# Selecting the first factors from both halves of x in one matmul, with W's first tile in a transfer of its own and VectorE's builds in the head at other units

**Trace summary.** One profiled execution on the slowest core, in us unless ns is written; L12 is line 12 of the kernel. 1 busy time (PEld: TensorE's weight loads), 2 busy tenths in 40 slices (PEclk: granted clock), 3 DMA queues, 4 the chain that ended last, 5 costly groups with the idle time before them and its releaser, 6 DMA issues.

```text
span 874.8 us, 10621 instructions
## 1 busy us (share of the span) xinstructions
PE 858.7 (98%) x3742; PEld 704.5 (81%) x3742; DVE 752.5 (86%) x923; ACT 323.0 (37%) x376; POOL 5.6 (1%) x23
## 2 busy tenths in 40 slices
PE   9999899999999999999999999999999999999996
PEld 6778687878888788888888888888888888787885
DVE  5998998999898989889988898898988958687796
ACT  3433234334343334333333333333344524242431
POOL 2000000000000000000000000000000000000000
PEclk9999999999999999999999999999999999999999
DMA  9969311414364565653919439174281362818501
GB/s 266 284 206 312 90 73 36 157 48 157 115 196 155 178 227 174 235 151 125 308 60 320 137 113 320 53 256 131 97 321 47 97 194 67 247 59 265 140 1 48
DMA packets 78141, 141.40 MB, mean 162 GB/s; under 512 B 9321, under 2 KB 9577, under 8 KB 78089
## 3 DMA queue, kind: packets, MB, share of 16 engines
q1 hardware_dynamic: 65833, 117.86, 42.3%
q10 hardware_dynamic: 12256, 22.88, 7.7%
HBM read 126.09 MB, written 14.61 MB: 161 GB/s over the span
## 4 chain that ended last, share of the span: by engine, by line
PE 85%; DVE 10%; issue 3%; DMA 1%; ACT 0%; DVEq 0%; ACTq 0%
PE psum L1020 28%; PE psum L1022 28%; PE psum L1021 28%; DVE acc L934 5%; DVE w_lo L907 3%; DVE a_lo L900 1%; DVE w_raw L924 1%; DMA w_raw<-w 1%; PE psum L1040 1%; DVE prod L879 0%; PE psum L1045 0%; ACT w_hi L833 0%; DVE sums L892 0%; DVE sums L890 0%; DVE sums L889 0%
## 5 line engine op out<-in xcount | busy, mean ns | idle before, releaser
L1020 PE MATMUL psum<-w_hi,a_hi 128*128 128x512 f32 x1234 | 481.7, 390 | 7.0 <-DVE w_lo L907 4.1
L1021 PE MATMUL psum<-w_lo,a_hi 128*128 128x512 f32 x1234 | 480.2, 389 | 0.0
L1022 PE MATMUL psum<-w_hi,a_lo 128*128 128x512 f32 x1234 | 480.2, 389 | 0.0
L833 ACT CAST w_hi<-w_raw 128x1024 fp32r<-128x1024 f32 (+1 forms) x328 | 286.0, 890 | 486.2 <-DVE w_raw L924 208.4
L907 DVE TENSOR_TENSOR w_lo<-w_raw,w_hi 128x1024 fp32r<-128x1024 f32 (+1 forms) x328 | 328.4, 1018 | 38.8 <-ACT w_hi L833 37.5
L1020 PEld LDWEIGHTS psum<-w_hi,a_hi 128*128 128x128 f32 x1234 | 231.6, 188 | 61.0 <-DVE w_lo L907 9.6
L1022 PEld LDWEIGHTS psum<-w_hi,a_lo 128*128 128x128 f32 x1234 | 231.6, 188 | 48.3
L1021 PEld LDWEIGHTS psum<-w_lo,a_hi 128*128 128x128 f32 x1234 | 231.7, 188 | 47.4
L934 DVE SCALAR_TENSOR_TENSOR acc<-psum,scale,acc 128x512 f32<-128x512 f32 x296 | 206.9, 747 | 65.7 <-PE psum L1022 65.4
L924 DVE TENSOR_TENSOR w_raw<-w_raw 128x1024 f32<-128x1024 f32 (+1 forms) x136 | 155.4, 1143 | 3.2 <-DMA w_raw<-w 2.8
L879 DVE TENSOR_TENSOR prod<-left,right 128x512 f32<-128x512 f32 (+1 forms) x50 | 34.3, 685 | 0.0
(11 more groups left out here) (47 smaller groups left out, 70.9 us busy)
## 6 DMA issues: line engine op xcount, KB each, us to landing
w_raw<-w SPq DMA_DIRECT2D x16, 1536.0 KB, 9.4
w_raw<-w SPq DMA_DIRECT2D x12, 1024.0 KB, 6.2
w_raw<-w SPq DMA_DIRECT2D x14, 768.0 KB, 5.0
w_raw<-w SPq DMA_DIRECT2D x8, 1280.0 KB, 7.2
w_raw<-w SPq DMA_DIRECT2D x18, 512.0 KB, 6.9
q_list<-prod ACTq DMA_DIRECT2D x35, 256.0 KB, 3.3
left<-q_list SPq DMA_DIRECT2D x9, 512.0 KB, 9.3
p_list<-prod ACTq DMA_DIRECT2D x16, 256.0 KB, 6.1
```

The costliest lines, as they stand in the source:

```text
L833: nc.scalar.copy(w_hi[0:rows, unit.ring:unit.ring + unit.width, :], w_raw[0:rows, unit.raw:unit.raw + unit.width, :]).then_inc(hi_ready, 1)
L1020: nc.tensor.matmul(psum[:, bank, :], hi, wh, start=start, stop=False, skip_group_check=True)
L1021: nc.tensor.matmul(psum[:, bank, :], hi, wl, start=False, stop=False, skip_group_check=True)
L1022: return nc.tensor.matmul(psum[:, bank, :], lo, wh, start=False, stop=stop, skip_group_check=True)
```

**Old kernel.**

| | before |
| --- | --- |
| median of 3 runs | 878.67 us (876.68 to 880.71) |
| profiled execution, its own time | 876.86 us |
| its span in the trace | 874.8 us |
| PE busy | 858.7 us, 98% |
| DVE busy | 752.5 us, 86% |
| ACT busy | 323.0 us, 37% |
| HBM traffic over the span | 161 GB/s |

**Computes.**

```python
pairs, trips = combinations(range(64), 2), combinations(range(64), 3)
pw = x[:, pairs[:, 0]] * x[:, pairs[:, 1]]                       # x: (512, 64) float32
tp = x[:, trips[:, 0]] * x[:, trips[:, 1]] * x[:, trips[:, 2]]
feats = concatenate([x, pw, tp], axis=1)                         # 64 + 2016 + 41664 columns
h = feats @ W + b                                                # W: (43744, 512) float32
hn = (h - mean(h)) * rsqrt(var(h) + 1e-5) * gamma + beta         # mean and variance of each row
return relu(hn)
```

**Change tried.**

`x_t` now holds x transposed twice, one copy below the other, in 128 rows, and `sel` likewise. The lower half of x becomes the remainder and the upper half stays the rounded part, so one matmul over 128 rows gives what two over 64 rows gave. `sel` comes in two transfers and is rounded in two steps. Seven matmuls on ones stand ahead of the selection and three more between its two parts. The first tile of W that is used has its own transfer, ahead of the other tile of its load. For the first two units ACT copies the selected factor ahead of rounding W, DVE makes `w_lo` between `a_hi` and `a_lo`, and PE runs its four matmuls on `w_hi` before it waits for `w_lo`. The order and the units of the builds, multiplications and sums in the head differ.

```diff
--- before.py
+++ after.py
@@ -88,19 +88,20 @@
 
 
 
+
 SELECTED = 2
 
-WARM = 8
+WARM, WARM_MORE = 7, 3
 
 
 def selections():
     import numpy as np
-    sel = np.zeros((D, SELECTED * 2 * P), np.float32)
+    sel = np.zeros((2 * D, SELECTED * 2 * P), np.float32)
     for f in range(SELECTED):
         for p0, rows, j, k in pair_runs(PT - 1 - f):
             for r in range(rows):
-                sel[j, f * 2 * P + p0 + r] = 1.0
-                sel[k + r, f * 2 * P + P + p0 + r] = 1.0
+                sel[[j, D + j], f * 2 * P + p0 + r] = 1.0
+                sel[[k + r, D + k + r], f * 2 * P + P + p0 + r] = 1.0
     return sel
 
 
@@ -397,18 +398,18 @@
 CHUNK_ORDER = [1, 2, 8, 7, 3, 4, 5, 6]
 TILE_ORDER = [e for c in CHUNK_ORDER for e in ((2 * c, 2 * c - 1) if c > CHUNKS else (2 * c - 1, 2 * c))]
 S_ORDER = [c for c in CHUNK_ORDER if c <= CHUNKS]
-BUILDS = [("first", 1), ("first", 2), ("K", 2), ("S", 1), ("T", PT), ("T", PT - 1), ("S", 2), ("T", PT - 2), ("T", PT - 3),
-          ("K", 3), ("S", 3), ("K", 4), ("K", 5), ("S", 4), ("S", 5), ("K", 6), ("S", 6)]
+BUILDS = [("first", 1), ("first", 2), ("S", 1), ("K", 2), ("T", PT), ("T", PT - 1), ("S", 2), ("T", PT - 2), ("T", PT - 3),
+          ("K", 3), ("S", 3), ("K", 4), ("S", 4), ("K", 5), ("S", 5), ("K", 6), ("S", 6)]
 BUILDS += [("two", n) for n in range(TWOS)]
 BUILT = {b: n + 1 for n, b in enumerate(BUILDS)}
 
-BUILD_AT = {("K", 2): 8, ("S", 1): 9,
-            ("T", PT): 12, ("T", PT - 1): 13, ("S", 2): 13, ("T", PT - 2): 15, ("T", PT - 3): 16,
-            ("K", 3): 22, ("S", 3): 24, ("K", 4): 25, ("K", 5): 28, ("S", 4): 29,
+BUILD_AT = {("S", 1): 6, ("K", 2): 7,
+            ("T", PT): 10, ("T", PT - 1): 11, ("S", 2): 11, ("T", PT - 2): 13, ("T", PT - 3): 14,
+            ("K", 3): 17, ("S", 3): 20, ("K", 4): 21, ("S", 4): 25, ("K", 5): 26,
             ("S", 5): 33, ("K", 6): PAIR_FIRST[1] + 4, ("S", 6): PAIR_FIRST[2] + 6}
 
-PROD_AT = {2: 3, 3: 5, 4: 8, 5: 9, 6: 11, 7: 12, 8: 17, 9: 18, 10: 20, 11: 21, 12: 23, 13: 24, 14: 27, 15: 28}
-SUMS_AT = {5: 1, 10: 2, 20: 3, 26: 4, 30: 5, PAIR_FIRST[1] + 8: 6}
+PROD_AT = {2: 3, 3: 4, 4: 7, 5: 8, 6: 9, 7: 10, 8: 14, 9: 15, 10: 18, 11: 19, 12: 22, 13: 23, 14: 29, 15: 31}
+SUMS_AT = {3: 1, 8: 2, 18: 3, 23: 4, 30: 5, PAIR_FIRST[1] + 8: 6}
 
 FIRST_PACK, LAST_PACK = PAIR_FIRST[4] + 6, PAIR_FIRST[BIG - 1]
 PACK_TIME = {}
@@ -477,11 +478,12 @@
 
         x_in = sem("x_in")
         acc_in = sem("acc_in")
-        start_in = [sem("start_in_x"), sem("start_in_sel")]
+        start_in = [sem(f"start_in{n}") for n in range(1 + SELECTED)]
         selected = sem("selected")
         warm_set = sem("warm_set")
         warm_ready = sem("warm_ready")
         sel_ready = sem("sel_ready")
+        first_w = sem("first_w")
         x_split = sem("x_split")
         factor_copied = sem("factor_copied")
         first_prod = sem("first_prod")
@@ -579,9 +581,10 @@
             return [(hi, lo, sums[:] if kind == "S" else halves(prod_two(n)))]
 
 
-        bias, x_at, sel_at = w_raw[:, RAW - 1, :], w_raw[0:D, CHUNKS - 1, :], w_raw[0:D, 2 * CHUNKS - 1, :]
-
-        sel_hi, x_hi, x_lo, warm = w_hi[0:D, RING - 2, :], w_hi[0:D, RING - 1, :], w_lo[0:D, RING - 1, :], w_lo[:, RING - 2, :]
+        bias, x_at, sel_at = w_raw[:, RAW - 1, :], w_raw[:, CHUNKS - 1, :], w_raw[:, 2 * CHUNKS - 1, :]
+
+        sel_hi, x_halves, warm = w_hi[:, RING - 2, :], w_hi[:, RING - 1, :], w_lo[:, RING - 2, :]
+        sel_parts = [slice(f * 2 * P, (f + 1) * 2 * P) for f in range(SELECTED)]
         first_places = {CHUNKS - 1, 2 * CHUNKS - 1}
 
         def result(m):
@@ -706,7 +709,7 @@
             for n, at in enumerate(LOADS):
                 if len(HEAD) <= n and at.pack < 0:
                     later_loads.setdefault(max(q for q, first in enumerate(PAIR_FIRST) if first <= at.first), []).append(n)
-            sp.dma_start(x_at, x_t).then_inc(start_in[0], 16)
+            sp.dma_start(x_at, x_t[:, :]).then_inc(start_in[0], 16)
             gather(2)
             sp.dma_start(scale[:, :, 0:D], x.rearrange("(m p) d -> p m d", p=P)).then_inc(x_in, 16)
             sp.dma_start(bias, b.to_broadcast([P, OUT])).then_inc(acc_in, 16)
@@ -803,15 +806,26 @@
                 src = w[row:row + at.n * P, :].rearrange("(t p) o -> p t o", p=P)
                 act.dma_start(w_raw[:, at.slots[0]:at.slots[-1] + 1, :], src).then_inc(w_landed[at.kind], 16)
 
-            act.dma_start(sel_at, sel).then_inc(start_in[1], 16)
-            load_head(0)
-            act.wait_ge(start_in[1], 16)
-            nc.scalar.copy(sel_hi, sel_at).then_inc(sel_ready, 1)
+            for n, k in enumerate(sel_parts):
+                act.dma_start(sel_at[:, k], sel[:, k]).then_inc(start_in[1 + n], 16)
+
+            at = LOADS[0]
+            row = w_row(at.group, at.e) + (at.n - 1) * P
+            act.dma_start(w_raw[:, at.slots[-1], :], w[row:row + P, :]).then_inc(first_w, 16)
+            row = w_row(at.group, at.e)
+            act.dma_start(w_raw[:, at.slots[0]:at.slots[-1], :],
+                          w[row:row + (at.n - 1) * P, :].rearrange("(t p) o -> p t o", p=P)).then_inc(w_landed[at.kind], 16)
+            for n, k in enumerate(sel_parts):
+                act.wait_ge(start_in[1 + n], 16)
+                nc.scalar.copy(sel_hi[:, k], sel_at[:, k]).then_inc(sel_ready, 1)
             load_head(1)
             head = 2
             for u, unit in enumerate(UNITS):
                 for kind, n in BUILDS_BEFORE.get(u + ACT_LEAD, []) if u + ACT_LEAD < N_UNITS else []:
                     build_hi(kind, n)
+                if u < SELECTED:
+                    act.wait_ge(selected, u + 1)
+                    nc.scalar.copy(right[:, u, :], psum[:, SELECT_BANK + 2 * u + 1, :]).then_inc(factor_copied, 1)
                 while u > 1 and head < len(HEAD) and LOADS[head].after_lo <= max(u - 1, 0):
                     load_head(head)
                     head += 1
@@ -828,13 +842,12 @@
                     act.wait_ge(w_used, unit.ring_free)
                 if unit.t:
                     act.wait_ge(t_ready, unit.t)
+                elif u == 0:
+                    act.wait_ge(first_w, 16)
                 else:
                     act.wait_ge(w_landed[LOADS[unit.load].kind], landed(unit.load))
                 nc.scalar.copy(w_hi[0:rows, unit.ring:unit.ring + unit.width, :],
                                w_raw[0:rows, unit.raw:unit.raw + unit.width, :]).then_inc(hi_ready, 1)
-                if u < SELECTED:
-                    act.wait_ge(selected, u + 1)
-                    nc.scalar.copy(right[:, u, :], psum[:, SELECT_BANK + 2 * u + 1, :]).then_inc(factor_copied, 1)
             for m in range(BT):
                 act.wait_ge(veps_ready, m + 1)
                 nc.scalar.activation(small[:, m, 1:2], small[:, m, 0:1], ACT.Sqrt).then_inc(root_ready, 1)
@@ -860,6 +873,8 @@
                 hi, lo = tile_place(f + 1)
                 src = to.rearrange("p (v b) -> p v b", v=2)
                 nc.vector.tensor_copy(hi, src).then_inc(first_hi, 1)
+
+                split_lo(f)
                 dve.wait_ge(first_hi, f + 1)
                 nc.vector.tensor_tensor(lo, src, hi.bitcast(F32), ALU.subtract).then_inc(a_ready, 1)
 
@@ -940,9 +955,10 @@
             dve.wait_ge(warm_set, 1)
             nc.vector.tensor_copy(warm, sums[:, 0:2, :].rearrange("p a b -> p (a b)")).then_inc(warm_ready, 1)
             dve.wait_ge(start_in[0], 16)
-            nc.vector.tensor_copy(x_hi, x_at).then_inc(x_split, 1)
+            nc.vector.tensor_copy(x_halves, x_at).then_inc(x_split, 1)
             dve.wait_ge(x_split, 1)
-            nc.vector.tensor_tensor(x_lo, x_at, x_hi.bitcast(F32), ALU.subtract).then_inc(x_split, 1)
+            lower = x_halves[D:2 * D, :]
+            nc.vector.tensor_tensor(lower, x_at[D:2 * D, :], lower.bitcast(F32), ALU.subtract).then_inc(x_split, 1)
 
             done = 0
             for u, unit in enumerate(UNITS):
@@ -952,9 +968,10 @@
                     sums_of(SUMS_AT[u])
                 for kind, n in BUILDS_BEFORE.get(u, []):
                     build_lo(kind, n)
-                split_lo(u)
                 if u < SELECTED:
                     build_first(u)
+                else:
+                    split_lo(u)
                 while own and max(ADDS[own[0]].unit - ADD_LEAD, ADDS[own[0]].lo - 1) <= u:
                     add(own.pop(0))
                 if u == 3:
@@ -1001,18 +1018,19 @@
         @block.tensor
         def _(pe):
             pe.wait_ge(warm_ready, 1)
-            for _ in range(WARM):
-                nc.tensor.matmul(psum[:, SELECT_BANK + 3, :], warm[:, 0:P], warm, start=True, stop=True)
-            pe.wait_ge(sel_ready, 1)
-            pe.wait_ge(x_split, 1)
+            def keep_warm(n):
+                for _ in range(n):
+                    nc.tensor.matmul(psum[:, SELECT_BANK + BT - 1, :], warm[:, 0:P], warm, start=True, stop=True)
+
+            keep_warm(WARM)
+            pe.wait_ge(x_split, 2)
```

(24 more changed lines are left out.)

**After the run.** About level: a run takes 0.3% more time than it did.

The changed kernel takes 880.27 us (median of 11 runs, 878.76 to 882.0) against 877.65 us before (11 runs, 875.51 to 880.71): a ratio of 1.003, 95% interval 1.0019 to 1.004. It is slower by 0.3%. The profiled execution took 878.76 us, the shortest of the eleven, and its span is 876.9 us; before they were 876.86 and 874.8.

The account below looks back on a forecast made before the run. TensorE, busy for nearly the whole span, was taken as the bound. Gains of 1.3 us (start), 1.2 us (pace) and 1.8 us (idle), 4.3 us in all, off 878.67 us gave 874.4 us, range 870.8 to 878.2.

Parts of the forecast that it names:

- The first real matmul 1.3 us earlier: At TensorE's start: a halved selection and earlier copy bring the first real matmul from 9.66 to about 8.3 us.
- 1.2 us from the pace of TensorE, as half of 2.4: First real unit: three more matmuls on ones bring the fast pace forward, 0.2 us per matmul, half of 2.4 us counted.
- 1.8 us of idle time removed by moving builds to other units: Head: of 4.0 us of TensorE idle time, where VectorE is late with drains and builds, 1.8 us goes.
- The hole ahead of the first drain: On VectorE, a wait of 3.21 us before its first drain, into which the first sums were to move.
- The warning about gathered rows: Head: with DMA full around 16 to 20 us, earlier builds may find rows late, so VectorE and then TensorE stand.
- That nothing behind the head swallows or gives back time: Behind the head, TensorE has no idle time to swallow a gain, so the 4.3 us won should stay.
- The way to the other side: Head: moved builds delay drains, some 3 us more idle than the start gives back, 881.5 us; slower by over 0.5%: 0.05.

**Why the prediction was wrong.**

The main cause of the slower kernel is the moved builds, multiplications and sums in the head. With them put back to their old units, and the new start kept, the kernel took 874.62 us; with them moved, 880.27 us. They cost 5.65 us (5.4 us counted by each kernel's ratio to the kernel before in its own session); the new start alone wins 2.6 us. The forecast also set out from 878.67 us, where the kernel before took 877.65 us over eleven executions, so its base was 1.0 us too high.

- **The first real matmul 1.3 us earlier: right, a little small.** It came 1.6 us earlier, at 8.05 us instead of 9.66. The doubled x landed later (VectorE's first step on it at 3.76 us, before 3.39), and this did not matter.
- **1.2 us from the pace of TensorE, as half of 2.4: the size was wrong, and so was its reason.** The first unit took 2.86 us instead of 4.96, 2.1 us won. Start and pace together put TensorE 3.75 us ahead when the fourth unit began, where 2.5 us had been counted. The prediction gave this to the three added matmuls on ones; without them, the new start took 874.65 us, no different. What brought the pace forward stayed open.
- **1.8 us of idle time removed by moving builds to other units: this step failed, and with it the sum.** It took an earlier unit for a better one. TensorE's waits in the head went from 4.3 us to 8.6 us, all for `w_lo`, the remainder of a tile of W, which stands in VectorE's one queue behind whatever was moved ahead of it. Three ways show in the trace. At unit 4, VectorE waits 1.96 us for gathered rows with `w_lo` behind it, and TensorE stands 1.51 us; with that multiplication back at unit 5, and one build a unit later, the kernel took 878.61 us. At unit 8, a multiplication and four sums stand directly behind a drain (the scaling and adding of a finished group) of 2.7 us, and TensorE stands 1.87 us; no run put this one right alone, so it rests on the trace. At units 15, 18, 19 and 23, the input of a build is made exactly two units ahead of it, and as ScalarE runs two units ahead, VectorE waits 1.6 us for ScalarE each time; with those four builds one unit later, the kernel took 878.56 us, and VectorE still waited 1.04 to 1.98 us for ScalarE three times. The two repairs win 1.7 us each. If these add, 2.2 of the 5.65 us remain, and how they divide was not run singly; the moves at units 3 to 14 cost 2.8 us and the later ones 2.85 us.
- **TensorE's clock, which the prediction counted only at the start, may have a part of about 1 us.** Eight of the eleven executions of the changed kernel had a mean granted clock of 0.994 to 0.996 and took 879.94 to 882.00 us; the other three had 0.998 and took 878.76 to 879.45 us, and the kept trace is one of these. With the units put back and the new start kept, the five executions at 0.998 took 873.94 to 874.82 us. So some 5 us of the cost are there at an equal mean clock. Whether the moved units cause the rest is open: the kernel before has means from 0.992 to 0.998 as well.
- **The hole ahead of the first drain was filled, as foretold.** The wait of 3.21 us is gone and the first sums run in it. But in it VectorE had waited for TensorE, which was at work without a gap; filling it took away none of TensorE's waits, and with the moves at units 3 to 14 alone, this one among them, the kernel took 877.42 us against 874.62 us without.
- **The warning about gathered rows was right and was given too little weight.** In the seven traces in which VectorE waits for the rows of this tile, they land between 19.04 and 19.90 us, whatever the start does (19.39 in the changed kernel, 19.34 with the multiplication one unit later, 19.90 with the old start). A start that brings VectorE there sooner only waits longer. With the moved units, the trace of the new start is 2.8 us ahead of that of the old start at unit 3 and 0.5 us at unit 8; over whole runs the new start wins 0.7 us there (880.95 to 880.27) and 2.6 us with the units of before.
- **That nothing behind the head swallows or gives back time: right.** From the first unit behind the head to the end of the span it is 761.7 us before, 761.5 us after, and 761.7 us with the new start alone.
- **The way to the other side was named, for 881.5 us, with a chance of 0.05.** It spoke of late drains; in the trace the drains release TensorE in time and `w_lo` is late. The chance was far too small: the order of two coupled queues had not been followed unit by unit, though the kernel and the diff give every number for it (a build at 17, its multiplication at 15, a lead of 2).

**What to carry to other kernels.**

Where one engine runs a fixed number of steps ahead of another, the input of a build must be made more steps ahead of it than that lead: the kernel before left one or two steps to spare, the change left none in four places, and each cost VectorE a round trip of 1.6 us. One step to spare is no safe margin either: with it VectorE still waited 1.04 us, and 1.98 us where two builds fell on one unit. In an in-order queue, moving work earlier is only good if what then stands behind it can wait; put extra work neither directly behind a drain that already takes a unit's time, nor ahead of data that lands at a fixed time. A change that joins a gain and a new schedule should be run in parts: here one part won 2.6 us and the other lost 5.65.

**What the runs showed of the hardware.**

TensorE ran at the slower of its two levels, 1.2 GHz, in the first unit of the kernel before (0.43 us from one matmul to the next), although it had been at work since 1.92 us, and at 2.4 GHz (0.23 us) from its second unit on; the profile's granted clock reads 1.00 in both. In all six profiled runs with the new start the fast pace was there at the first real matmul, at 8.03 to 8.19 us, even behind an idle time of 1.01 us, and the first unit took 2.84 to 2.87 us. The old start varied: with it and the moved units, the selecting matmuls, of 64 rows, already ran 0.24 us apart at 6.18 us, then TensorE stood 1.32 us, and the first eight matmuls of the first unit ran 0.43 us apart, at a granted clock that reads 0.54; that unit took 4.42 us. So the 64 rows of the old selection do not keep the pace slow. What brings it forward is open: the rows, the number and the gaps of the matmuls changed together, and the old start has two traces only.

The pace can fall again later. Two traces with moved units, one of each start, have eight matmuls 0.43 us apart in the unit behind the wait of 1.91 us, near 37 to 40 us, at a granted clock of 0.51; the traces of the changed kernel and of its two repairs, with the same unit behind a wait of 1.87 to 1.91 us, have none.

The Trainium skill, in TensorE: Matmul & The Clock Gate, section Wait — 56ns, not 53.3ns?, gives start-to-start times of 426.7 and 215.7 ns for 512 columns at the two levels. The slow one agrees with the 0.43 us here; the fast one is a little below the 0.227 us measured in this kernel, and here the measurement decides.
